# Graph attention's leaky slope as a maximum of two sums on VectorE, and its row score on GpSimd and VectorE

**Profiler page.** One profiled execution on the slowest core, in us unless ns is written; L12 is line 12 of the kernel. 1 busy time (PEld: TensorE's weight loads), 2 busy tenths in 40 slices (PEclk: granted clock), 3 DMA queues, 4 the chain that ended last, 5 costly groups with the idle time before them and its releaser, 6 DMA issues.

```text
span 900.7 us, 14229 instructions
## 1 busy us (share of the span) xinstructions
PE 785.8 (87%) x3852; PEld 610.0 (68%) x3852; DVE 666.3 (74%) x1822; ACT 592.9 (66%) x1225; POOL 239.8 (27%) x737
## 2 busy tenths in 40 slices
PE   3999998889999999999579999989887776999986
PEld 3788876667779898777356666657665324777774
DVE  4687766598777777676779989985776564787873
ACT  3365543697777666565378899985665655877773
POOL 4444410000000000010645554415663004333220
PEclk9899999999999999999659999999999886999999
DMA  8400000000000000000000000001000000001101
GB/s 225 126 0 0 0 1 1 0 0 1 1 0 1 1 1 0 1 1 0 1 1 1 1 1 1 0 1 44 4 1 0 0 0 1 24 28 33 35 24 47
DMA packets 21450, 13.71 MB, mean 15 GB/s; under 512 B 749, under 2 KB 19866, under 8 KB 21402
## 3 DMA queue, kind: packets, MB, share of 16 engines
q1 hardware_dynamic: 21402, 13.13, 5.2%
HBM read 8.94 MB, written 4.19 MB: 15 GB/s over the span
## 4 chain that ended last, share of the span: by engine, by line
PE 53%; DVE 16%; issue 12%; ACT 11%; POOL 4%; DVEq 1%; DMA 1%; ACTq 0%; POOLq 0%; SPq 0%
PE bank L309 12%; PE bank L311 12%; PE bank L310 12%; PE bank L680 7%; PE bank L523 5%; ACT scratch_f L890 3%; PE bank L686 3%; DVE scratch_f L1237 2%; ACT scratch_f L302 2%; ACT scratch_f L899 1%; DVE ln_stats L265 1%; ACT scratch_f L1046 1%; POOL ln_root L288 1%; DVE z_kept L1449 1%; DVE x_stream L1302 1%
## 5 line engine op out<-in xcount | busy, mean ns | idle before, releaser
L890 ACT ACTIVATE scratch_f<-bank,lstm_bias 128x512 f32<-128x512 f32 (+1 forms) x252 | 147.3, 639 | 25.2 <-PE bank L311 18.2
L523 PE MATMUL bank<-ident,scratch_f 128*128 128x128 f32 x720 | 108.8, 290 | 48.9 <-ACT scratch_f L1046 16.2
L302 ACT ACTIVATE scratch_f<-x_stream,ln_bias,ln_rstd 128x128 f32 (+1 forms) x256 | 104.8, 482 | 46.9 <-POOL ln_bias L294 46.9
L523 PEld LDWEIGHTS bank<-ident,scratch_f 128*128 128x128 f32 x720 | 86.0, 148 | 72.0 <-issue 26.3
L493 POOL TENSOR_TENSOR scratch_f<-col_hi,col_lo 128x512 f32 (+1 forms) x16 | 34.7, 2172 | 309.2 <-DVE col_lo L1253 279.6
L309 PE MATMUL bank<-col_hi,scratch_r 128*128 (+2 forms) x252 | 94.2, 374 | 6.7 <-ACT scratch_f L890 4.2
L680 PE MATMUL bank<-scratch_f 128*128 128x512 f32 (+3 forms) x256 | 95.8, 517 | 3.8 <-DVE scratch_f L1286 3.8
L309 PE MATMUL bank<-scratch_r 128*128 128x512 f32 (+4 forms) x224 | 84.8, 379 | 12.0 <-DVE state_lo L1253 8.6
L310 PE MATMUL bank<-col_lo,scratch_r 128*128 (+2 forms) x252 | 93.5, 371 | 0.0
L311 PE MATMUL bank<-col_hi,scratch_r 128*128 (+2 forms) x252 | 93.2, 370 | 0.0
L309 PE MATMUL bank<-adjT_hi,scratch_r 128*128 128x512 f32 x192 | 79.4, 413 | 13.7 <-DVE scratch_r L1391 9.4
(11 more groups left out here) (187 smaller groups left out, 1832.0 us busy)
## 6 DMA issues: line engine op xcount, KB each, us to landing
x_stream<-in_x SPq DMA_DIRECT2D x16, 256.0 KB, 5.2
out_x<-x_stream SPq DMA_DIRECT2D x16, 256.0 KB, 2.3
adj_rows<-in_adj SPq DMA_DIRECT2D x2, 1024.0 KB, 6.2
scratch_f<-in_L_gnn_Whh SPq DMA_DIRECT2D x1, 768.0 KB, 9.5
scratch_f<-in_L_gnn_W SPq DMA_DIRECT2D x2, 128.0 KB, 2.3
scratch_f<-in_L_gnn_Wqkv SPq DMA_DIRECT2D x1, 192.0 KB, 3.2
scratch_f<-in_L_gnn_Wg SPq DMA_DIRECT2D x2, 64.0 KB, 6.0
gat_w<-in_L_gnn_W SPq DMA_DIRECT2D x1, 64.0 KB, 1.8
```

Of the source, the lines that this page charges most:

```text
L302: i = act.activation(N[:, st.ring(lag, ring), c, :], X[:, bass.ds(b, 1), c, :].rearrange("p o d -> p (o d)"), ACT.Relu, bias=nbias[:, r, c ...
L523: mm = pe.transpose(bank[bk][:, i * P:(i + 1) * P], s, ident[:, :])
L890: i = act.activation(tile_view(TG[:, k, g, :], p), tile_view(bank[4 * k + g], p), ACT.Tanh, bias=lstm_bias[:, p - 1, g:g + 1], scale=1.0 i ...
```

**Old kernel.**

| | before |
|---|---|
| time, median of 3 runs (us) | 904.37 (901.26 to 907.21) |
| the profiled execution's own time (us) | 902.46 |
| its span (us) | 900.7 |
| PE busy | 785.8 us, 87% |
| DVE (VectorE) busy | 666.3 us, 74% |
| ACT (ScalarE) busy | 592.9 us, 66% |
| POOL (GpSimd) busy | 239.8 us, 27% |
| chain of waits by engine | PE 53%, DVE 16%, issue 12%, ACT 11%, POOL 4% |

**Reference program.**

```python
def _L1_gnn_ref(h, adj_matrix, W, a):
    ALPHA = 0.2
    Fout = W.shape[1]
    Wh = jnp.einsum('bnf,fo->bno', h, W)
    a1, a2 = (a[:Fout, 0], a[Fout:, 0])
    s1 = Wh @ a1
    s2 = Wh @ a2
    e = s1[:, :, None] + s2[:, None, :]
    e = jnp.where(e >= 0, e, ALPHA * e)
    e = jnp.where(adj_matrix[None] == 0, -jnp.inf, e)
    attention = jax.nn.softmax(e, axis=-1)
    h_prime = jnp.einsum('bij,bjo->bio', attention, Wh)
    return h_prime
...
    h = jnp.maximum(_layernorm(x, axis=-1), 0.0)
    x = x + _L1_gnn_ref(h, adj, L1_gnn_W, L1_gnn_a)
```

**Modification.** The scores are now max(s2 + 0.8 s1, 0.2 s2): within a row this differs from the leaky value by the constant 0.2 s1, which the softmax removes. ScalarE writes 0.2 s2 once a batch (S2S), and VectorE forms the maximum in four l rows, and then adds the mask and takes the row's largest value in four u rows that read SBUF. The four relus, the four v rows and the small steps on s1 and the row top are gone. 0.8 s1 is no longer a product on TensorE: GpSimd multiplies the normalized rows with one vector (512 columns) and adds the two halves of each (256 columns), and VectorE reduces the rest to 4 columns. All four copies of transposed probabilities are now ScalarE's, over three banks in place of two.

```diff
--- before.py
+++ after.py
...
+        gat_spare = sb("gat_spare", [P, 2, T])
+        S2S = gat_spare[:, 0, :]
+        NV = gat_spare[:, 1, :].rearrange("p (a b) -> p a b", b=P)
...
@@ -494,8 +497,19 @@
                                        ALU.add).then_inc(gat["col"], 1)
                 if st.has(1):
                     ln_scale(pool, st, 1, 1)
+                if st.has(2):
+
+                    b, r = st.b(2), st.ring(2, 2)
+                    pool.wait_ge(ln_normed, NB + b + 1)
+                    if st.from_(2, 1):
+                        pool.wait_ge(gat["s1"], b)
+                    pool.tensor_tensor(NV, N[:, st.ring(2, 4), :, :], gat_v1_row[:, None, :].to_broadcast([P, CH, P]),
+                                       ALU.mult).then_inc(gat["nv"], 1)
+                    pool.wait_ge(gat["nv"], b + 1)
+                    pool.tensor_tensor(NV[:, :, 0:P // 2], NV[:, :, 0:P // 2], NV[:, :, P // 2:P],
+                                       ALU.add).then_inc(gat["nv_half"], 1)
             pool.wait_ge(h_split, SUB[SKIP] + 2 * SKIP)
-            pipeline(pool, 4, 4, 1, gat_step)
+            pipeline(pool, 4, 4, 2, gat_step)
...
@@ -671,8 +686,11 @@
             def attend(st, s):
 
                 b, r = st.b(4), st.ring(4, 4)
-                pe.wait_ge(s["pt_act"], 2 * b + 2)
-                pe.wait_ge(s["pt_dve"], 2 * b + 2)
+                if s is gat:
+                    pe.wait_ge(gat["pt_act"], 4 * b + 4)
+                else:
+                    pe.wait_ge(att["pt_act"], 2 * b + 2)
+                    pe.wait_ge(att["pt_dve"], 2 * b + 2)
...
+            def gat_probs_t(st, c):
+
+                b = st.b(3)
+                pe.wait_ge(gat["exp"], 4 * b + c + 1)
+                if c == 3 or st.from_(3, 1):
+                    pe.wait_ge(gat["pt_act"], 4 * b + (0, -2, -1, 1)[c])
+                transposes4(4 + c % 3, [U[:, st.ring(3, 2), c, i * P:(i + 1) * P] for i in range(CH)]
+                            ).then_inc(gat["pt_mm"], 1)
+
             def gat_step(st):
                 if st.has(0):
-                    if st.from_(0, 2):
-                        pe.wait_ge(gat["s1"], st.b(0) - 1)
                     back_to_rows(st, gat)
                 if st.has(1):
                     rows_to_col(st, gat, 1)
                 if st.has(4):
                     attend(st, gat)
                 if st.has(3):
-                    probs_t(st, gat, 0, 4)
-                    probs_t(st, gat, 1, 4)
+                    gat_probs_t(st, 0)
+                    gat_probs_t(st, 1)
                 if st.has(4):
                     project_out(st, gat, gat_w[:, :])
                 if st.has(3):
-                    probs_t(st, gat, 2, 4)
-                    probs_t(st, gat, 3, 4)
+                    gat_probs_t(st, 2)
+                    gat_probs_t(st, 3)
                 if st.has(1):
                     b, r = st.b(1), st.ring(1, 2)
                     pe.wait_ge(gat["nt"], b + 1)
                     if st.from_(1, 2):
-                        pe.wait_ge(gat["u"], 4 * b - 4)
-                    pe.matmul(bank[2 + r][:, :], gat_v2[:, :], NT, start=True, stop=True)
-                    if st.has(0):
-                        pe.wait_ge(gat["x_new"], b + 2)
-                    for c in range(CH):
-                        mm = pe.matmul(bank[0][:, c:c + 1], NT[:, c * P:(c + 1) * P], gat_v[:, 0:1],
-                                       start=True, stop=True)
-                    mm.then_inc(gat["proj"], 1)
+                        pe.wait_ge(gat["l"], 4 * b - 4)
+                        pe.wait_ge(gat["scaled"], b - 1)
+                    pe.matmul(bank[2 + r][:, :], gat_v2[:, :], NT, start=True, stop=True).then_inc(gat["proj"], 1)
...
@@ -945,39 +966,48 @@
                     act.wait_ge(s["out_mm"], b)
                 act.activation(AG, bank[7][:, :], ACT.Copy).then_inc(s["ag"], 1)
 
+            def gat_pt_copy(st, c):
+
+                b = st.b(3)
+                act.wait_ge(gat["pt_mm"], 4 * b + c + 1)
+                if c == 0 and st.from_(3, 1):
+                    act.wait_ge(gat["ag_mm"], b)
+                act.activation(PT[:, :, c * P:(c + 1) * P],
+                               bank[4 + c % 3][:, :].rearrange("p (a b) -> p a b", b=P),
+                               ACT.Copy).then_inc(gat["pt_act"], 1)
+
             def gat_step(st):
-                def relu_part(c):
+                if st.has(2):
 
                     b = st.b(2)
-                    if c == 0:
-                        act.wait_ge(gat["s1_8"], b + 1)
-                    act.wait_ge(gat["u"], 4 * b + c + 1)
-                    if c >= 1 or st.from_(2, 1):
-                        act.wait_ge(gat["v"], 4 * b + c)
-                    act.activation(bank[6][:, :], U[:, st.ring(2, 2), c, :], ACT.Relu, bias=s1x[:, c:c + 1],
-                                   scale=1.0 - SLOPE).then_inc(gat["relu"], 1)
-
-                for c in range(CH):
-                    if st.has(3):
-                        exp_row(st, 3, c, gat)
-                        if c == 3:
-                            pt_copy(st, 3, 2, gat, 4)
-                    if st.has(2):
-                        relu_part(c)
-                    if st.has(4) and c == 2:
-                        attended(st, 4, gat)
-                    if st.has(3) and c == 2:
-                        pt_copy(st, 3, 0, gat, 4)
-                    if st.has(1) and c == 0:
-                        b = st.b(1)
-                        act.wait_ge(gat["t2"], b + 1)
-                        if st.from_(1, 1):
-                            act.wait_ge(gat["proj"], b)
-                        act.activation(NT, bank[1][:, :], ACT.Copy).then_inc(gat["nt"], 1)
+                    act.wait_ge(gat["proj"], b + 1)
+                    if st.from_(2, 1):
+                        act.wait_ge(gat["l"], 4 * b)
+                    act.activation(S2S, bank[2 + st.ring(2, 2)][:, :], ACT.Copy, scale=SLOPE).then_inc(gat["scaled"], 1)
+                if st.has(3):
+                    exp_row(st, 3, 0, gat)
+                if st.has(1):
+                    b = st.b(1)
+                    act.wait_ge(gat["t2"], b + 1)
+                    if st.from_(1, 1):
+                        act.wait_ge(gat["proj"], b)
+                    act.activation(NT, bank[1][:, :], ACT.Copy).then_inc(gat["nt"], 1)
+                if st.has(3):
+                    exp_row(st, 3, 1, gat)
+                    exp_row(st, 3, 2, gat)
+                if st.has(4):
+                    attended(st, 4, gat)
+                if st.has(3):
+                    gat_pt_copy(st, 0)
+                    exp_row(st, 3, 3, gat)
+                    gat_pt_copy(st, 1)
+                    gat_pt_copy(st, 2)
                 if st.has(0):
                     if st.from_(0, 4):
                         act.wait_ge(gat["ag_mm"], st.b(0) - 3)
                     ln_apply(act, st, 0, 1, 4)
+                if st.has(3):
+                    gat_pt_copy(st, 3)
...
@@ -1125,7 +1156,8 @@
                         then(dve.tensor_copy(gat_v[:, :], bk[:, 0:2]))
                         then(dve.tensor_scalar(gat_v2[:, :], ones[:, :], gat_v[:, 1:2], None, ALU.mult))
                         then(dve.tensor_scalar(w_qk[:, :], bk[:, P:2 * P], float(D) ** -0.5, None, ALU.mult))
-                        i = dve.tensor_copy(w_vo[:, :], bk[:, 2 * P:3 * P])
+                        then(dve.tensor_copy(w_vo[:, :], bk[:, 2 * P:3 * P]))
+                        i = dve.tensor_scalar(gat_v1_row[:, :], bk[:, 3 * P:4 * P], 1.0 - SLOPE, None, ALU.mult)
...
 
             def gat_step(st):
+                def l_row(c):
+
+                    b, r = st.b(2), st.ring(2, 2)
+                    if c == 0:
+                        dve.wait_ge(gat["scaled"], b + 1)
+                        if st.from_(2, 2):
+                            dve.wait_ge(gat["pt_mm"], 4 * b - 4)
+                    dve.scalar_tensor_tensor(out=U[:, r, c, :], in0=bank[2 + r][:, :], scalar=s1[:, c:c + 1],
+                                             in1=S2S, op0=ALU.add, op1=ALU.max).then_inc(gat["l"], 1)
+
                 def u_row(c):
 
                     b, r = st.b(2), st.ring(2, 2)
-                    dve.tensor_tensor_reduce(U[:, r, c, :], bank[2 + r][:, :], A[:, c, :], 1.0, NEG, ALU.add,
+                    dve.wait_ge(gat["l"], 4 * b + c + 1)
+                    if c == 0 and st.from_(2, 1):
+                        dve.wait_ge(gat["bias"], b)
+                    apart(dve)
+                    dve.tensor_tensor_reduce(U[:, r, c, :], U[:, r, c, :], A[:, c, :], 1.0, NEG, ALU.add,
                                              ALU.max, top[:, c:c + 1]).then_inc(gat["u"], 1)
 
-                def v_row(c):
-
-                    b, r = st.b(2), st.ring(2, 2)
-                    dve.wait_ge(gat["relu"], 4 * b + c + 1)
-                    dve.scalar_tensor_tensor(out=U[:, r, c, :], in0=U[:, r, c, :], scalar=SLOPE, in1=bank[6][:, :],
```

(99 more changed lines are left out.)

**Effect.** Run time went up by 4.6%.

The changed kernel takes 944.81 us (944.23 to 945.52, 4 runs) against 904.89 us before (901.26 to 907.21, now 4 runs): 1.0458 times as long, 95% interval 1.0431 to 1.0485. That is slower by 39.9 us, although VectorE and ScalarE are busy for less time and TensorE's recorded matmuls fall from 3852 to 3726.

The account below looks back on a forecast made before the run. A ring of waits through VectorE and GpSimd was taken to bound graph attention: 13.4 us a step against 9.89, 49 us more over some 14 steps, plus 4 us for the clock, giving 957 us, 8 times in 10 between 937 and 977.

Parts of the forecast that it names:

- a ring of 13.4 us: Steady graph-attention step, ln_stats through GpSimd's norm chain and product back to ln_stats: 13.4 us against 9.89, 49 us more.
- GpSimd's product with its half addition: GpSimd's part of that 13.4 us: product 2.2 us, from the col_hi and col_lo sum, half addition 1.1.
- seven rows and the x update: VectorE's work between the wait for the score and the reciprocal: 5.2 us a step, a row about 0.65.
- reciprocal and ln_stats: VectorE's end of the 13.4 us, after the x update: 1.0 us a step.
- reduction and signals: VectorE's reduction of GpSimd's product, with the signals between engines: 0.5 us a step, an estimate.
- The norm chain: GpSimd's normalization work after VectorE's ln_stats, ahead of the product in GpSimd's order: 3.4 us a step.
- the product's ring: The binding chain of waits, from ln_stats by GpSimd's norm chain and product to VectorE's rows: 13.4 us a step.
- ScalarE's ring: Chain through ScalarE's normalizing and scaled copy: about 12.5 us a step even with a free product, 36 us more.
- 4 us for TensorE's clock: Added to the total because PE would be busy about 62% of a step, with a lower granted clock expected.
- case for the other side: If GpSimd's product came early enough, TensorE would bind at 8.25 us a step, 882 us; faster by over 1%: 0.04.

**Why the prediction was right, and where it missed.**

The main cause of the loss is the order of VectorE's step. A ring here is a chain of waits from VectorE's layer-norm statistics (ln_stats) of one step, through other engines, back to ln_stats of the next; a step can't be shorter than its longest ring. The change makes VectorE begin a step by waiting for two inputs, the row score by way of GpSimd and the scaled copy of the scores by way of ScalarE. Both stand, in those engines' own orders, behind the norm chain that the ln_stats of the step before starts. Seven of the eight score rows (l and u rows) then stand between that wait and the next ln_stats. With the x update and ln_stats moved to the head of VectorE's step, and nothing else, the changed kernel took 906.82 us in place of 944.81, against 902.55 for the kernel before.

Point by point:

- The prediction said that the changed kernel would be slower, 957 us with a range of 937 to 977. It took 944.81, against 904.89 before.
- It took 14 steps to go round a ring of 13.4 us, 3.5 us over the 9.89 of the kernel before. A steady step measured 12.77 us, 2.88 more, and 14 times that is 40.3 us against 39.9 measured. That these agree so well is partly chance: in the traces the 14 steps grew by 37.0 us, since the kernel before was slower than 9.89 us a step in the first four, too, and the run in the changed kernel's trace was already 5.7 us behind before graph attention, for a reason that isn't the change's.
- The mis-sized term is GpSimd's product with its half addition: 3.3 us, by GpSimd's existing addition of two 128x512 tiles (col_hi and col_lo), where the trace has 1.26 and 0.73, 2.0 us with the gap between. That addition costs 2.14 us for the same 512 columns in the same trace. It reads both inputs at a step of four elements (16 bytes), and the product reads neighbours. The Trainium skill, page "GPSIMD Engine Reference", section "Performance pitfalls for Q7 kernels", says that reads at a byte step over 8 cost about half as much again for each element. The trace agrees in direction, with 2.14 against 1.26 us, but the step was not tried alone, and one operation adds where the other multiplies.
- The other terms were near: seven rows and the x update 5.2 against 5.12 us, reciprocal and ln_stats 1.0 against 0.96, reduction and signals 0.5 against 0.55. The norm chain was 3.4 against 3.77, since its first operation took 0.60 us beside one of VectorE's u rows, where the kernel before has 0.20. So about 0.4 us of the 2.88 is contention and not order.
- The prediction named the product's ring as the one that binds, and ScalarE's as a floor of about 12.5 us. This step failed: as the product was cheap, ScalarE's ring bound, at 12.77 us, and the product's stood at 12.56 in most steps when the scaled copy was moved out. With only the product moved ahead of the norm chain the kernel took 944.62 us, with only the scaled copy moved ahead of ScalarE's normalizing 942.65, with both 921.85.
- The prediction added 4 us for TensorE's clock. The granted clock did fall, to 0.87 in the middle of the stage against 1.00 before, but no piece of TensorE's work is in the chain of waits of the steady steps, so there it cost nothing. Behind the last step, one pass of eight attention matmuls in the chain took 5.22 us at a granted clock of 0.68, where the kernel before took 3.45 at 1.00 for the like pass; but from the stage's last ln_stats to the next layer's first it took only 0.5 us more (15.34 against 14.80). So the 4 us had no counterpart in the trace.
- The prediction's case for the other side had TensorE binding at 8.25 us a step and 882 us, and held that no engine's own work would fill 9.89 us. With the rings opened by the move in VectorE's order, that remark failed: in a window of 26 us VectorE was busy 25.32 and TensorE 21.88, and the steady steps took 10.90 us on the average. VectorE's operations had become longer where they ran beside GpSimd's. The changed kernel does not get under the kernel before in any order that was tried; whether some other order does is open.

**What to carry to other kernels.**

In a software pipeline whose engines run in program order, write down the rings: from an operation of one step, by every engine that stands behind it in its own order, back to the same operation a step later. The busy shares of the fullest engines can fall, and the time still rises with the longest ring. What starts a long chain on other engines (here x update and ln_stats) belongs ahead of the bulk of its engine's step, and work for an older batch ahead of the chain that it doesn't need. When two rings have nearly one length, cutting one shows next to nothing; cut both, or the part that they share. And count on the engines to overlap more once a ring is open, which can make their own operations longer.

**What the runs showed of the hardware.**

VectorE and GpSimd slow each other when a VectorE operation reads two operands from SBUF. The u row of the kernel before reads PSUM and the mask, and took 0.68 to 0.69 us all 64 times. The changed u row (L1357) reads the l row and the mask from SBUF. Next to idle GpSimd it takes the same 0.69 us. In the run with x update and ln_stats at the head of VectorE's step, two of the four u rows of a steady step fell beside GpSimd's product and half addition and took about 1.52 and 1.11 us; the mean of all was 0.955. The timeline of that run:

```profile
556.56 1.28 POOL L506 TENSOR_TENSOR gat_spare<-scratch_f,gat_v_row 128x512 f32<-128x512 f32 x1
556.87 1.52 DVE L1357 CUSTOM_DVE_ANT_0 scratch_f<-scratch_f,adj_rows 128x512 f32<-128x512 f32 x1
...
557.92 1.06 POOL L509 TENSOR_TENSOR gat_spare<-gat_spare 128x256 f32<-128x256 f32 x1
...
558.42 1.11 DVE L1357 CUSTOM_DVE_ANT_0 scratch_f<-scratch_f,adj_rows 128x512 f32<-128x512 f32 x1
```

In the step before this one, a VectorE operation on 4 columns lasts until GpSimd's addition ends (547.27 + 2.56 = 549.83 and 547.91 + 1.95 = 549.86 us). In this step it comes ahead of the addition and takes 0.17 us:

```profile
547.27 2.56 POOL L496 TENSOR_TENSOR scratch_f<-col_hi,col_lo 128x512 f32 x1
...
547.91 1.95 DVE L1390 TENSOR_SCALAR soft_bias<-row_top 128x4 f32<-128x4 f32 x1
...
559.57 0.17 DVE L1390 TENSOR_SCALAR soft_bias<-row_top 128x4 f32<-128x4 f32 x1
...
560.62 2.15 POOL L496 TENSOR_TENSOR scratch_f<-col_hi,col_lo 128x512 f32 x1 [1.64 <-PE bank L537]
```

This is what parts the steps of that run. Of eight steady steps, the five in which the 4-column operation took 1.95 us were 11.54 to 11.67 us long, and the three in which it took 0.17 us 9.99 to 10.14.

The l rows read one PSUM and one SBUF operand and a scalar, and stayed at 0.73 to 0.75 us in every run. GpSimd pays as well: in the changed kernel the first small operation of its norm chain took 0.60 us in place of 0.20, and in the run with both the product and the scaled copy moved ahead, the product took 1.73 us and not 1.26. The Trainium skill, page "SBUF — State Buffer", section "Who interferes with whom", says that a VectorE instruction with two SBUF inputs contends with a GpSimd instruction that reads SBUF, that one with at most one such input outside the two-port modes doesn't, and that tensor_scalar can enter such a mode. By that rule the u rows are hit, the 4-column operation can be, and the l rows aren't, and the traces agree. The reordered change stays 4.3 us (0.6%) behind the kernel before. Five steps longer by some 1.6 us are about 8 us, so this contention may well be all of that, but no run took the overlap away.
